# Transformer block on eight cores: Q's low part of the first block earlier on VectorE, its copy on SyncE's queue, and ten dummy products in place of seventeen

## What was changed

`KQ_p2, 0, 0, 1` is the subtraction on VectorE that makes the low part of Q for block (0, 0). It moves from behind the LayerNorm of half 1 to directly behind the low part of K. The one copy that reads it, `stack, 0, 0, 2, 1, 5`, leaves GpSimd's list and goes to SyncE's, directly behind the copy of K's low part. The dummy products become seven in place of eight ahead of the first score product, none in place of four ahead of `st, 0, 1, A, 0`, three as before ahead of `wvt, 1, 1`, and none in place of two ahead of `attn, 1`.

```diff
-FILL = {("max0", 0, 0, 0): 8, ("st", 0, 1, "A", 0): 4, ("wvt", 1, 1): 3, ("attn", 1): 2}
+FILL = {("max0", 0, 0, 0): 7, ("wvt", 1, 1): 3}
+
+
+def placed_after(order, task, behind):
+
+    order.remove(task)
+    order.insert(order.index(behind) + 1, task)
+
+
+for engine in ("gpsimd", "sync"):
+    if ("stack", 0, 0, 2, 1, 5) in ORDERS[engine]:
+        ORDERS[engine].remove(("stack", 0, 0, 2, 1, 5))
+ORDERS["sync"].insert(ORDERS["sync"].index(("stack", 0, 0, 2, 0, 2)) + 1, ("stack", 0, 0, 2, 1, 5))
+placed_after(ORDERS["vector"], ("KQ_p2", 0, 0, 1), ("KQ_p2", 0, 0, 0))
+STACKER = {copy: queue for copy, queue in STACKER.items() if copy != (0, 0, 1, 5)}
```

## The computation

```python
def layer(x):                        # x: (4, 1024, 256) float32, 16 heads of 16
    x = x + layernorm(attn(layernorm(x)))
    return x + layernorm(ffn(layernorm(x)))

def attn(x):
    q = einsum("bsd,hde->bhse", x, W_q) + b_q
    k = einsum("bsd,hde->bhse", x, W_k) + b_k
    v = einsum("bsd,hde->bhse", x, W_v) + b_v
    scores = where(causal, einsum("bhse,bhte->bhst", q, k) / sqrt(16), -inf)
    return einsum("bhst,bhte->bshe", softmax(scores), v).reshape(...) @ W_o.T + b_o

def ffn(x):                          # weights are int32 values times 1/127, hidden width 768
    return einsum("bsh,dh->bsd", silu(x @ wg.T) * (x @ wu.T), wd)
```

## The kernel as it stood

| what | value |
|---|---|
| median of 3 runs | 126.91 us (126.35 to 128.19) |
| the profiled execution's own time | 126.33 us |
| its span on the slowest core (core 2) | 124.5 us; the other cores 123.2 to 124.3 us |
| busy share of the span | TensorE 90%, VectorE 73%, ScalarE 67%, GpSimd 52% |
| mean granted TensorE clock, by core | 0.988 to 0.999 |

### One profiled run, no edit

The page is one execution under the profiler, slowest core; times in us unless marked ns, Lnnn a source line. Parts: engine busy times, 40 slices in busy tenths (PEclk is TensorE's granted clock), DMA queues, the critical chain, the costliest instruction groups (busy, mean ns, idle before and its releaser), DMA issues. The chain is left out here.

```text
span 124.5 us, 3289 instructions; the slowest of 8 cores (123.2 to 124.5 us)
## 1 busy us (share of the span) xinstructions
PE 112.1 (90%) x1055; PEld 77.4 (62%) x1055; DVE 90.8 (73%) x259; ACT 83.0 (67%) x169; POOL 64.5 (52%) x167
## 2 busy tenths in 40 slices
PE   1999995999989898999999999999999899999930
PEld 0466981876745545656465565546855499999920
DVE  2678885694699899897997984991255659727872
ACT  4047674247995878999999968668798704946500
POOL 7427689588699573732420540272096316470660
PEclk9999999999999999999999999999999999999995
DMA  3993485999546636870000000000000000000022
GB/s 90 218 267 45 125 238 153 245 269 235 140 129 174 191 87 153 204 223 3 6 0 1 5 1 6 0 1 0 8 0 5 0 0 3 0 5 0 8 84 84
DMA packets 9808, 10.61 MB, mean 85 GB/s; under 512 B 1567, under 2 KB 8318, under 8 KB 9790
## 3 DMA queue, kind: packets, MB, share of 16 engines
q1 hardware_dynamic: 9406, 9.59, 29.1%
q0 software_dynamic: 384, 0.79, 2.3%
HBM read 4.99 MB, written 0.52 MB: 44 GB/s over the span
## 5 line engine op out<-in xcount | busy, mean ns | idle before, releaser
L948 DVE CUSTOM_DVE_ANT_0 junk<-psum,mask 128x256 bf16<-128x256 f32 (+1 forms) x64 | 49.6, 816 | 8.7 <-PE psum L1318 7.2
L1115 ACT ACTIVATE probs<-psum 128x512 f32<-128x512 f32 x64 | 34.2, 611 | 6.2 <-PE psum L1338 5.9
L1318 PE MATMUL psum<-k_stack,q_stack 96*128 96x512 bf16 (+1 forms) x96 | 24.0, 346 | 2.3 <-DMA q_stack<-part_q 1.5
L1338 PE MATMUL psum<-q_stack,k_stack 99*128 99x256 bf16 (+3 forms) x192 | 23.2, 247 | 0.8 <-DVE row_max L948 0.5
L1338 PEld LDWEIGHTS psum<-q_stack,k_stack 99*128 99x128 bf16 x192 | 14.9, 97 | 9.2 <-ACT probs L1115 2.0
L785 POOL TENSOR_TENSOR rstd<-moments,neg_half 128x1 f32<-128x1 f32 (+1 forms) x16 | 9.5, 600 | 17.6 <-DVE moments L884 17.4
L1360 PE MATMUL psum<-probs,v_all 128*32 128x256 f32 (+2 forms) x320 | 16.9, 340 | 0.5 <-POOL probs L849 0.5
L1360 PEld LDWEIGHTS psum<-probs,v_all 128*32 128x32 f32 x320 | 9.2, 109 | 7.2 <-issue 3.4
L833 POOL CAST max_part<-row_max 128x4 bf16<-128x4 f32 (+2 forms) x14 | 2.6, 187 | 20.3 <-DVE row_max L948 20.3
L1318 PEld LDWEIGHTS psum<-k_stack,q_stack 96*128 96x128 bf16 x96 | 7.5, 97 | 8.7 <-issue 3.2
L849 POOL TENSOR_SCALAR_AFFINE_SELECT probs<-probs 128x256 f32<-128x256 f32 x24 | 9.2, 415 | 5.1 <-ACT probs L1115 4.1
(11 more groups left out here) (148 smaller groups left out, 225.6 us busy)
## 6 DMA issues: line engine op xcount, KB each, us to landing
k_stack<-part_k SPq DMA_DIRECT2D x24, 128.0 KB, 3.2
x_in<-in_x_keys SPq DMA_DIRECT2D x4, 256.0 KB, 5.1
q_stack<-part_q POOLq DMA_DIRECT2D x12, 64.0 KB, 2.8
w_int<-in_wg SPq DMA_DIRECT2D x4, 192.0 KB, 3.6
w_int<-in_wu SPq DMA_DIRECT2D x4, 192.0 KB, 3.3
q_stack<-part_q SPq DMA_DIRECT2D x12, 64.0 KB, 2.0
w_int<-in_wd SPq DMA_DIRECT2D x4, 192.0 KB, 4.0
x<-in_x_own SPq DMA_DIRECT2D x2, 256.0 KB, 5.8
```

The source lines that it names most:

```text
L948: nc.vector.tensor_tensor_reduce(out=junk[:, at % 2, 0:n], in0=scores, in1=mask[:, S - n:], scale=1.0, scalar=MASKED, op0=ALU.add, op1=ALU ...
L1115: nc.scalar.activation(prob_unit(X, g, q, hh)[:, 0:columns(X, q)], banks("st", *a)[0][:, 0:columns(X, q)], ACT.Exp, scale=HD ** -0.5)\
L1318: ins = nc.tensor.matmul(bank[half][:, 0:width], q_stack[0:TERM_ROWS, X, h, t * P:(t + 1) * P], k_stack[0:TERM_ROWS, half, h, 0:width], st ...
L1338: ins = nc.tensor.matmul(to[:, at:at + n], k_stack[0:SCORE_ROWS, j // KT, g * GROUP + h, (j % KT) * P:(j % KT + 1) * P], q_stack[0:SCORE_R ...
```

## A guess before measuring

The prediction took the last copy of Q's first block to bound the start of the scores, with TensorE full later up to 118 us. Gains 1.0 + 0.25 + 0.45 = 1.7 us gave 125.2 us, range 124.2 to 126.5.

## Timing with the edit

| kernel | median | range | runs |
|---|---|---|---|
| before | 126.91 us | 126.35 to 128.31 | 11 |
| changed | 126.00 us | 125.36 to 128.83 | 11 |

A forecast was written before the change was run, and what follows sets the result against it.

The forecast's parts named there:

- The subtraction costs nothing in VectorE's idle time: VectorE ahead of half 1's LayerNorm: the 0.42 us subtraction fits for nothing into 0.87 us of waiting for GpSimd.
- The first product comes 1.0 us earlier: Start of the score products on TensorE: Q's last copy, issued near 17.24, lands about 20.7 us, not 21.75; gain 1.0 us.
- That gain passes on: After the first score product: maxima, split and shifted scores hang on it, and TensorE is full to 118 us; 1.0 us kept.
- The four dummies ahead of the shifted scores are worth 0.25 us: TensorE at 39.53 us: they hold it some 0.85 us, part only becomes waiting for the shift or VectorE; 0.25 us counted.
- The two dummies ahead of the output projection are worth 0.45 us: TensorE at 98.88 us: they hold the projection 0.5 us with inputs nearly ready and no gap behind; 0.45 us counted.
- The low clock as the way to a slower kernel: Dense stretch behind the removed later dummies: two microseconds of TensorE products at half speed would cost 2 us, giving 127.2 us.

## Looking back

### Why the forecast was nearly right, and which step missed

The forecast was 125.2 us, 1.7 us under 126.91, in a range of 124.2 to 126.5. Measured were 126.00 us and a ratio of 0.990 (0.9856 to 0.9943), 1.3 us less (0.7 to 1.8). The direction and the range held, and the time stayed within 2%, as forecast. The main cause of the gain is two pieces of TensorE's time: the first score product comes 0.4 us earlier, as the last of Q's copies is issued earlier, and the output projection comes 0.44 us earlier, as two dummy products ahead of it are gone. Together these are 0.84 us, which the interval of the times allows; where the rest up to its middle of 1.3 us lies was not found, so a part of the closeness of 1.7 and 1.3 is luck. Moving only the subtraction and its copy, with all the old dummies kept, gave a ratio of 0.992 (0.9874 to 0.997) and the same 0.4 us in its trace; changing only the dummies gave 0.998 (0.992 to 1.0034), which by its time is inconclusive, while its trace shows the 0.43 us on every core.

**The subtraction costs nothing in VectorE's idle time.** Right. It runs at 14.92 us on core 2, and the LayerNorm behind it still waits 0.60 us for GpSimd's roots.

**The first product comes 1.0 us earlier.** This is the step that missed. The forecast took the next copy in line, the second of the two that GpSimd issues for Q's middle part, and gave it the 3.47 us from issue to product that the low part's copy had needed. The copy was the right one, and its issue was 1.0 us earlier (4.51 us after the start of Q's high part on ScalarE in place of 5.49, core 2). But the product followed 4.0 us after it at the median core, where before it followed 3.4 us after the last issue (8.51 less 4.51, 8.91 less 5.49). Why the landing takes longer is open. More traffic does not explain it at the median core: between that issue and the first product the DMA share was 0.68 before and 0.69 after, and on core 2, where it rose from 0.59 to 0.79, the time grew least, from 3.47 to 3.65 us. From Q's high part to the first product the median core went from 8.91 to 8.51 us, 0.4 us in place of 1.0. The forecast was also read off one core, and core 2 moved further than the others (from 8.96 to 8.16 us). That its product starts at 20.71 us, just where the forecast had it, is luck: this core was 0.24 us ahead already at Q's high part. That it was GpSimd's order that ended this wait was shown by issuing the two middle copies also ahead of the reciprocal roots that GpSimd computes for the LayerNorm: the stretch fell to 7.74 to 7.81 us on all eight cores and the wait for the transfer was gone. The kernel was not measurably faster for it (a ratio of 0.989, 0.9819 to 0.9959), as the LayerNorm came 1.0 us later.

The Trainium skill, in the page "DMA: Bandwidth & Descriptors", section "Issuing engines are not separate DMA queues", says that transfers started by different engines interleave on the same 16 DMA engines, and that spreading them saves only the time of issuing. The trace agrees in kind: with the copy of Q's low part left on GpSimd the median core needed 8.84 us to the first product, with it on SyncE 8.51, a difference no larger than one issue of 0.53 us, though the cores' values overlap.

**That gain passes on.** Right. From the first product to the end of the first group's weighing (the products of the probabilities with V) the median core took 17.07 us before and 17.08 after, and from the fifth group's weighing, near 62 us, to the eighth's every core takes the same to 0.02 us as before.

**The four dummies ahead of the shifted scores are worth 0.25 us.** Not confirmed and not refuted. In the traces they are worth nothing at the median core: from the first weighing to the three dummies that stay it took 58.05 us before, 58.24 us after and 58.05 us with the four put back. Without them TensorE gains 0.7 us on the cores where the shift (the row maxima, a copy of 3 KB into `q_stack`) has landed in time, but on others it then waits at 54 us, up to 1.9 us, for the next shift, which took 5.6 us from its issue to its use behind 1.0 MB of loads. What has clearly changed is the spread: 57.99 to 59.05 us on the 24 cores traced with the four, 57.35 to 60.77 on the 40 without, and the time is that of the slowest core. The mean spans of the cores lean to a gain, though: with only the dummies changed they fell from 124.28 to 123.46 us, 0.39 us more than the projection's 0.43 explains, and in another kernel 0.13 us more. So their price is open between nothing and some 0.4 us. With the last five loads moved behind this shift the wait vanished on all eight cores and came again at the following one, and the kernel was not faster (a ratio to the kernel before of 0.997, 0.9929 to 1.0011).

**The two dummies ahead of the output projection are worth 0.45 us.** Right: from the three dummies that stay to the projection it took 2.52 to 2.54 us before and 2.09 to 2.11 us in every kernel without the two, on every core.

**The low clock as the way to a slower kernel.** It is real, though it did not decide the result. In two of the kernels with seven dummies ahead of the first product, one core each waited 2.05 and 2.68 us for Q's copies and then got 0.50 of the clock in 22 to 24 or 24 to 26 us; the stretch behind took 18.68 and 18.31 us in place of 17.07. In the 16 core traces of the two kernels with eight dummies there the waits were at most 1.87 us and the clock held until 118 us. Six waits of 2.04 to 2.73 us on other cores left the clock alone, so a long wait is not enough, and whether one dummy more or less has a part in it is not shown. A third core, in the kernel with the middle copies ahead of the roots, waited 2.19 us for a shift and had 0.50 from 36 to 43 us; its stretch took 21.43 us. Behind the place of the four dummies the clock fell on two of the 40 cores traced without them (at 40 us, and at 57 us in the changed kernel itself, behind a stretch of waiting) and on none of the 24 traced with them; that is too few to give it a price. The Trainium skill, page "TensorE: Matmul & The Clock Gate", section "What's actually happening", says "the default state is throttled, and activity releases the throttle". The traces agree in part: all five falls came behind waits, but the rows show 1.00 also in the first 2 us, before TensorE had any work.

Left open: why some cores need 9.2 to 10.1 us from Q's high part to the first product where the others need 8.2 to 9.1. They began early (Q's high part at 10.9 to 11.9 us), but other cores that did so were not late.

### What to carry to other kernels

When one copy of a group is issued earlier, find which copy is then the last and don't give it the first one's landing time: here 1.0 us of earlier issue was worth 0.4 us, since the time from issue to product grew from 3.4 to 4.0 us. Dummy products ahead of a task that waits for a transfer may cost little or nothing, as taking them out can only move the wait, while those ahead of a task whose inputs are there, on an engine that is full up to the end, come back in whole (0.44 us, forecast as 0.45). Compare cores by a point in each core's own work, as they were up to 1.8 us apart and the change moved the median core by 0.8 us.

### What the runs showed of the hardware

A copy of 3 KB behind 1.0 MB of loads on the same queue took 5.6 us from issue to use, and made TensorE wait up to 1.91 us. The last of Q's 64 KB copies took 3.3 us from issue to landing at the median core before and 3.9 us after an issue 1.0 us earlier, with the DMA share the same to 0.01. Waits of TensorE of nearly one length (2.05 and 2.04 us) were followed by the low clock on one core and not on another. Behind the fifth group's weighing, near 62 us, with the DMA share at 0.01, the next three stretches, up to the eighth group's, of 12.0, 9.9 and 9.3 us repeated to 0.02 us on all cores of all eight kernels; the differences between cores came from the stretches before, in which transfers ran, and from five falls of the clock.
